# Attention probabilities as fp32 weights: values and a ones column move, and the results are turned back in fp32

**Profiler page.** How to read it: one execution, slowest core, us unless ns; L and a number is a source line. 1 busy time by engine, 2 the same in 40 slices (tenths; PEclk the granted TensorE clock), 3 DMA queues, 4 the chain that set the end, 5 groups by cost and what they waited for, 6 DMA issues and landing times. The chain is left out here.

```text
span 275.3 us, 6493 instructions; the slowest of 8 cores (272.0 to 275.3 us)
## 1 busy us (share of the span) xinstructions
PE 229.4 (83%) x2475; PEld 156.3 (57%) x2475; DVE 191.3 (69%) x534; ACT 170.0 (62%) x404; POOL 110.6 (40%) x194
## 2 busy tenths in 40 slices
PE   0098999999989999898989856878979959978886
PEld 0035666676657877677677733545545434433875
DVE  4547876776467999977777741795996937855664
ACT  4456676776766676444399220648977947888431
POOL 1643000003430004755455510034688998879000
PEclk9999999999999999999999995999997997999999
DMA  3799300000000000000000000000010000000001
GB/s 109 174 279 323 98 2 0 2 0 2 2 2 0 2 1 2 4 2 2 0 2 2 4 8 4 21 0 19 21 38 0 23 0 0 2 1 0 4 2 38
DMA packets 8314, 8.25 MB, mean 30 GB/s; under 512 B 2454, under 2 KB 6614, under 8 KB 8278
## 3 DMA queue, kind: packets, MB, share of 16 engines
q1 hardware_dynamic: 7440, 6.99, 9.1%
q10 hardware_dynamic: 838, 0.79, 1.0%
HBM read 6.73 MB, written 0.26 MB: 25 GB/s over the span
## 5 line engine op out<-in xcount | busy, mean ns | idle before, releaser
L1688 POOL TENSOR_TENSOR probs_lo<-probs,probs_hi 128x512 f16<-128x512 f32 (+3 forms) x48 | 43.7, 918 | 14.4 <-ACT probs_hi L1748 13.3
L1817 DVE TENSOR_REDUCE peak<-att_bank 128x1 f32<-128x512 f32 (+3 forms) x48 | 25.5, 547 | 14.0 <-PE att_bank L1981 12.5
L1747 ACT ACTIVATE probs<-att_bank 128x512 f32<-128x512 f32 (+3 forms) x48 | 23.8, 495 | 10.2 <-PE att_bank L2012 6.2
L732 ACT ACTIVATE off<-gru_bank 128x128 f16<-128x128 f32 x32 | 8.9, 278 | 24.1 <-PE gru_bank L1420 21.1
L1748 ACT ACTIVATE probs_hi<-att_bank 128x512 f16<-128x512 f32 (+3 forms) x48 | 23.7, 494 | 0.0
L1182 PE MATMUL gru_bank<-xT_hi,w_hi 128*128 128x512 f16 x24 | 8.3, 501 | 13.9 <-ACT w_hi L589 13.9
L1978 PE MATMUL att_bank<-k_a,q_a 67*128 67x512 f16 (+3 forms) x48 | 15.9, 340 | 4.5 <-DVE peak L1817 3.1
L1838 DVE RECIPROCAL share<-prob_sums 128x128 f32<-128x128 f32 x16 | 14.7, 936 | 6.3 <-ACT prob_sums L1730 6.2
L2009 PE MATMUL att_bank<-q_a,k_a 97*128 97x512 f16 (+3 forms) x48 | 16.4, 342 | 1.4 <-ACT probs_hi L1748 0.7
L1031 DVE SCALAR_TENSOR_TENSOR off_rh<-gru_bank,by_r 128x128 f16<-128x128 f32 x32 | 9.3, 291 | 11.8 <-PE gru_bank L1230 11.8
L2030 PE MATMUL att_bank<-probs_hi,v_hi 128*128 128x512 f16 (+3 forms) x48 | 16.3, 339 | 0.8 <-POOL probs_lo L1688 0.8
(11 more groups left out here) (348 smaller groups left out, 759.6 us busy)
## 6 DMA issues: line engine op xcount, KB each, us to landing
xT<-in_xT SPq DMA_DIRECT2D x2, 512.0 KB, 8.0
wo_raw<-in_woT SPq DMA_DIRECT2D x2, 512.0 KB, 8.1
w_raw<-in_W ACTq DMA_DIRECT2D x1, 512.0 KB, 10.3
w_raw<-in_W SPq DMA_DIRECT2D x1, 512.0 KB, 4.2
wq_raw<-in_wqT SPq DMA_DIRECT2D x1, 512.0 KB, 6.5
w_raw<-in_w1T SPq DMA_DIRECT2D x1, 512.0 KB, 7.2
w_raw<-in_w2T SPq DMA_DIRECT2D x1, 512.0 KB, 9.6
k_b<-k_a SPq DMA_DIRECT2D x3, 128.0 KB, 2.4
```

Of the source, the lines that this page charges most:

```text
L1688: G.tensor_tensor(tile_view(probs_lo[r], t), tile_view(probs[r], t), tile_view(probs_hi[r], t), ALU.subtract).then_inc(probs_split, 1)
L1747: A(tile_view(probs[r], t), tile, ACT.Exp, scale=SCORE_SCALE)
L1817: V.tensor_reduce(peak[:, c, g, qb:qb + 1], m_bank[turns.index(("max", i)) % 2][:, 0:max_width(i)], AX.X, ALU.max).then_inc(peak_done, 1)
```

**Timings so far.**

| | before |
|---|---|
| time, median of 3 runs | 276.51 us (275.9 to 276.99) |
| profiled execution: own time / span of its slowest core | 277.12 us / 275.3 us |
| TensorE matmul busy | 229.4 us (83%) x2475 |
| VectorE busy | 191.3 us (69%) x534 |
| ScalarE busy | 170.0 us (62%) x404 |
| GpSimd busy | 110.6 us (40%) x194 |
| L1688 GpSimd, low part of the probabilities, x48 | 43.7 us, 918 ns each |
| L1747, L1748 ScalarE, the two exponentials, x48 each | 23.8 and 23.7 us |
| L1838 VectorE, reciprocals of 128x128, x16 | 14.7 us, 936 ns each |
| share of L1688 in the chain that ended last | 7% |

**Computes.**

```python
x = x + attn(gru(x, cond))            # x: (2, 1024, 256)
x = x + ffn(cond2(x, cond))           # top 2 of 8 experts
# attn, 16 query heads, 4 key/value heads, 64 wide
q, k, v = x_pos @ Wq.T, x_pos @ Wk.T, x_tok @ Wv.T     # q turned by a phase
att = q @ k.T / 8 + slope * (i - j), causal
out = softmax(att) @ v                # each 4 query heads share k and v
out = out @ Wo.T
```

**Patch.** The exponential is taken once, in fp32. Each block of 128 (query, head) columns of the probabilities is the weight of one fp32 product, in which the 64 value columns and one column of ones move: the result has queries on the partitions and the sum in column 64. The reciprocal is then 4 numbers per partition. The normalised block is turned back to (head dimension, query) by fp32 products with the identity, two for each block, written into the same bank, and split from there by ScalarE and VectorE. `LAG` is 2, and the output products of all units but the last two are put into the last seven tiles' turns.

```diff
-LAG = 3
+LAG = 2
-        kept.v_hi, kept.v_lo = sb("v_hi", [P, NB, GROUPS, 2 * HD], F16), sb("v_lo", [P, NB, GROUPS, 2 * HD], F16)
+        kept.values = sb("values", [P, NB, GROUPS, HD + 1])
+        kept.ones16 = sb("ones16", [P, GROUPS, HD], F16)
...
+    def by_block(bank):
+        return bank.rearrange("p (b d) -> p b d", b=HALF_NB)
+    def turned(u):
+        return of_unit(u)[:, 0:2 * P].rearrange("p (c q) -> p c q", c=2)
+    SHARE_AT, TURN_AT, HIGH_AT, LOW_AT = LAG + 1, LAG + 3, LAG + 3, LAG + 4
+    def units_at(t, behind):
+        return [u for u in range(UNITS - 1) if last_tile[u] + behind == t]
+    OUTPUTS_FROM = len(tiles) - 7
...
     def run_pool(pool):
-            pool.wait_ge(probs_set, t + 1)
-            if t >= RING:
-                pool.wait_ge(probs_used, t - RING + 1)
-            G.tensor_tensor(tile_view(probs_lo[r], t), tile_view(probs[r], t), tile_view(probs_hi[r], t), ALU.subtract
-                            ).then_inc(probs_split, 1)
-            if g and n in (FIRST_LOW, SECOND_LOW):
-                outputs_low(g - 1, (FIRST_LOW, SECOND_LOW).index(n))
-            elif t >= LATE_FROM:
+            if t >= LATE_FROM:
+                pool.wait_ge(probs_set, t + 1)
                 next(late, None)
...
     def run_act(act):
-            A(tile_view(probs[r], t), tile, ACT.Exp, scale=SCORE_SCALE)
-            A(tile_view(probs_hi[r], t), tile, ACT.Exp, scale=SCORE_SCALE).then_inc(probs_set, 1)
+            A(tile_view(probs[r], t), tile, ACT.Exp, scale=SCORE_SCALE).then_inc(probs_set, 1)
...
-            if g and n == SECOND_PACK:
-                pack(g - 1, 1)
...
+        def att_high(u):
+            act.wait_ge(turned_back, u + 1)
+            A(att_hi[:, u // 2 * 2:u // 2 * 2 + 2, in_queries(u)], turned(u), ACT.Copy).then_inc(att_hi_set, 1)
...
     def run_dve(dve):
+        def normalize(u):
+            sums = by_block(of_unit(u))
+            dve.wait_ge(probs_used, last_tile[u] + 1)
+            V.reciprocal(share[u % 2][:, :], sums[:, :, HD]).then_inc(share_set, 1)
+            dve.wait_ge(share_set, u + 1)
+            if u >= 2:
+                dve.wait_ge(turned_back, u - 1)
+            V.tensor_tensor(att[u % 2][:, :, :], sums[:, :, 0:HD],
+                            share[u % 2][:, :].rearrange("p (b a) -> p b a", a=1).broadcast_to(by_query), ALU.mult).then_inc(att_set, 1)
+        def att_low(u):
+            at = (slice(0, P), slice(u // 2 * 2, u // 2 * 2 + 2), in_queries(u))
+            dve.wait_ge(att_hi_set, u + 1)
+            V.tensor_tensor(att_lo[at], turned(u), att_hi[at], ALU.subtract).then_inc(att_split, 1)
...
     def run_pe(pe):
         def use(t):
-            pe.wait_ge(probs_split, t + 1)
-            dst = o_bank[g % 2][half][:, P * first_block(t):]
-            for i, (p, v) in enumerate(((probs_hi, v_hi), (probs_hi, v_lo), (probs_lo, v_hi))):
-                mm = MM(dst, v[:, kb, g, :], tile_view(p[r], t), start=(kb == 0 and i == 0), stop=True, skip_group_check=True)
+            pe.wait_ge(probs_set, t + 1)
+            dst, first = by_block(o_bank[g % 2][half]), first_block(t)
+            for b in range(first, HALF_NB):
+                mm = MM(dst[:, b, 0:HD + 1], probs[r][:, P * (b - first):P * (b - first + 1)], values[:, kb, g, :],
+                        start=(kb == 0 and b == 0), stop=True, skip_group_check=True)
             mm.then_inc(probs_used, 1)
+        def turn_back(u):
+            pe.wait_ge(att_set, u + 1)
+            of_parity = ident[:, :].rearrange("p (c e i) -> p c e i", c=2, e=2)
+            for b in range(HALF_NB):
+                for e in range(2):
+                    mm = MM(turned(u)[HD * e:HD * (e + 1), :, QW * b:QW * (b + 1)], att[u % 2][:, b, :], of_parity[:, :, e, :],
+                            start=b == 0, stop=True, skip_group_check=True)
+            mm.then_inc(turned_back, 1)
...
         for t in range(len(tiles)):
             score(t)
             take(beside[t])
+            for u in units_at(t, TURN_AT):
+                turn_back(u)
...
             if t >= LAG:
                 use(t - LAG)
+            if t == OUTPUTS_FROM:
+                pe.wait_ge(late_split, 1 + IC)
+            if OUTPUTS_FROM <= t < OUTPUTS_FROM + UNITS - 2:
+                outputs(*divmod(t - OUTPUTS_FROM, 2))
         for t in range(len(tiles) - LAG, len(tiles)):
             use(t)
         pe.wait_ge(late_split, LATE_PARTS)
-        for g in range(GROUPS):
-            outputs(g, 0)
-        for g in range(GROUPS):
-            outputs(g, 1)
+        outputs(GROUPS - 1, 0)
+        turn_back(UNITS - 1)
+        outputs(GROUPS - 1, 1)
```

More of the change, by code:

```diff
@@ L799, in run_dve @@
         V.memset(zeros[:, :], 0.0)
-        V.memset(kept.v_hi[:, :, :, HD:2 * HD], 1.0).then_inc(warm_set, 1)
-        V.memset(kept.v_lo[:, :, :, HD:2 * HD], 0.0)
+        V.memset(kept.ones16[:, :, :], 1.0).then_inc(warm_set, 1)
+        V.memset(kept.values[:, :, :, HD], 1.0)
         V.memset(move[:, :, 0], 0.0)
@@ L1172, in keep_warm @@
             for _ in range(count):
-                MM(bank[0:HD, 0:GROUPS * HD], kept.v_hi[:, 0, 0, HD:2 * HD], kept.v_hi[:, 0, :, HD:2 * HD], start=True, stop=True)
+                MM(bank[0:HD, 0:GROUPS * HD], kept.ones16[:, 0, :], kept.ones16[:, :, :], start=True, stop=True)
         pe.wait_ge(warm_set, 1)
@@ L1503, in attention_phase @@
     ident, ident16, big_ident, ident_by_key = kept.ident, kept.ident16, kept.big_ident, kept.ident_by_key
-    q_a, k_a, v_hi, v_lo = kept.q_a, kept.k_a, kept.v_hi, kept.v_lo
+    q_a, k_a, values = kept.q_a, kept.k_a, kept.values
     q_b, k_b = sb("q_b", [P, GROUPS, NB, REP, QW], F16), sb("k_b", [P, GROUPS, T], F16)
@@ L1514, in attention_phase @@
     probs = [sb(f"probs{i}", [P, 512]) for i in range(RING)]
-    probs_hi = [sb(f"probs_hi{i}", [P, 512], F16) for i in range(RING)]
-    probs_lo = [sb(f"probs_lo{i}", [P, 512], F16) for i in range(RING)]
     table_out = sb("att_table_out", [P, 1])
-    prob_sums = [sb(f"prob_sums{i}", [P, 2, P]) for i in range(2)]
-    share = [sb(f"share{i}", [P, 2, P]) for i in range(2)]
-    att = sb("att", [P, IC, ROWS])
+    by_query = [P, NB // 2, HD]
+    share = [sb(f"share{i}", [P, NB // 2]) for i in range(2)]
+    att = [sb(f"att{i}", by_query) for i in range(2)]
     att_hi, att_lo = sb("att_hi", [P, IC, ROWS], F16), sb("att_lo", [P, IC, ROWS], F16)
@@ L1552, in attention_phase @@
     row_turned, row_set = sem("row_turned"), sem("row_set")
-    scores, probs_set, probs_split, probs_used = sem("scores"), sem("probs_set"), sem("probs_split"), sem("probs_used")
-    sums_packed, share_set = sem("sums_packed"), sem("share_set")
-    att_set, att_hi_set, att_split, last_split = sem("att_set"), sem("att_hi_set"), sem("att_split"), sem("last_split")
+    scores, probs_set, probs_used = sem("scores"), sem("probs_set"), sem("probs_used")
+    share_set, att_set, turned_back, att_hi_set, att_split = sem("share_set"), sem("att_set"), sem("turned_back"), sem("att_hi_set"), sem("att_split")
     y_sums, x1_set, f_set, f_hi_set, f_split = sem("y_sums"), sem("x1_set"), sem("f_set"), sem("f_hi_set"), sem("f_split")
@@ L1576, in attention_phase @@
     parts_before = [sum(PARTS[kind] for kind, _, _ in sides[:j]) for j in range(len(sides) + 1)]
+    lows_before = [sum(PARTS[kind] for kind, _, _ in sides[:j] if kind != "v") for j in range(len(sides) + 1)]
     COPIED = 2
@@ L1583, in bank_before, with emptied @@
         return max((i for i in range(j) if SIDE_BANK[i] == SIDE_BANK[j]), default=None)
+    def emptied(j):
+        return (side_hi, parts_before[j + 1]) if sides[j][0] == "v" else (side_lo, lows_before[j + 1])
     def needs(g, half):
@@ L1604, in attention_phase @@
     turns = before_tiles + [op for ops in beside for op in ops]
-    HALF_USED = [HALF_NB, PER_GROUP]
+    UNITS = 2 * GROUPS
+    last_tile = [max(t for t, (g, half, _) in enumerate(tiles) if 2 * g + half == u) for u in range(UNITS)]
     def max_width(i):
@@ L1619, in tile_view, with of_unit, in_queries @@
         return buffer[:, 0:P * (HALF_NB - first_block(t))]
[L1621 to L1630, removed]
+    def of_unit(u):
+        return o_bank[u // 2 % 2][u % 2]
+    def by_block(bank):
+        return bank.rearrange("p (b d) -> p b d", b=HALF_NB)
+    def in_queries(u):
+        return slice(P * (u % 2), P * (u % 2 + 1))
+    def turned(u):
[4 more added lines that the diff above has]
+    OUTPUTS_FROM = len(tiles) - 7
     def run_sync(sp):
@@ L1650, in run_pool @@
         G = nc.gpsimd
[L1652 to L1656, removed]
         def low_parts():
@@ L1680, in run_pool @@
         for t in range(len(tiles)):
-            r, g, n = t % RING, t // PER_GROUP, t % PER_GROUP
             for op, i in beside[t]:
@@ L1705, in side_high @@
             if kind == "v":
-                A(v_hi[:, 2 * n:2 * n + 2, :, 0:HD], bank[:, :].rearrange("p (a g d) -> p a g d", a=2, g=GROUPS), ACT.Copy,
```

(58 more changed lines are left out.)

**Outcome.** Change in run time: +3.8%.

| | before | after |
|---|---|---|
| time, median of 4 runs | 276.4 us | 286.69 us (286.05 to 287.41) |
| ratio | | 1.0381, 95% interval 1.0336 to 1.0426 |
| profiled execution: own time / span | 277.12 / 275.3 us | 286.52 / 284.4 us |
| TensorE matmul busy | 229.4 us (83%) | 247.2 us (87%) x2747 |
| TensorE share of the chain that ended last | 13% | 33% |

Slower by 10.3 us. The first thing to read is the view of all cores of the kernel after: span and mean granted clock of TensorE.

The account below looks back on a forecast made before the run. The prediction took TensorE alone to bound the attention loop after the change. Its terms, 21 - 8 - 3 - 4 = +6 us, gave 282 us, range 273 to 294, with chances 0.20 faster, 0.10 same, 0.70 slower.

Parts of the forecast that it names:

- TensorE's work would set the loop: Attention loop, 48 tiles: TensorE is nearly full, so GpSimd's relief pays only what TensorE left idle; TensorE's loop work grows 21 us.
- two weight loads of 0.114 us: Value products in the loop: one fp32 product is two loads, 0.23 us, hiding 65 moving columns; 144 take 33 us.
- the lighter way out: Value products: narrow fp32 loads and passes overlap better, 0.08 us a half, 10 us less, ending near 272 us; faster: 0.20.
- the heavier one: Value products: moving fp32 columns do not hide behind the load, adding 10 us and more; no chance of its own given.
- 10 were foreseen: Value products in TensorE's loop: 33 us of fp32 products replace about 23 us of removed products, 10 us more.
- The turns: Turning the blocks back on TensorE: 64 added fp32 products of 64 weight columns at half a load each, 7 us.
- The six groups of outputs in the loop: Six output groups move into the attention loop, under 0.86 us each, adding some 4 us of TensorE issue.
- Idle time given back: TensorE's idle time in the attention loop: about 8 us given back of near 11 us in all.
- The end: Last exponential to 260.89: reciprocals, packing and GpSimd's lag leave, a turn of about 1 us enters; some 4 us shorter.
- 3 us of low clock: TensorE's clock in the attention loop: 3 us lost to the low clock are given back.

**Why the time came out as it did.**

The main cause is TensorE's clock. In seven of the eight executions of the changed kernel one to four of the eight cores had a low mean clock (under 0.975, where the others had 0.980 to 0.988). In the kept traces the clock of such a core falls to 1.2 GHz some 27 us after the first tile's scores and stays there for 17.1 us, which costs 8.5 us; the slowest core is the metric, so 286.7 us is measured instead of the 278.8 us of the one execution in which no core had it. Where the waits of 0.67 to 0.88 us ahead of three of the row products were filled with moving fp16 products, 1 of 32 core executions was low and the time was 279.0 us. The rest, 2 to 3 us over 276.4, is that TensorE's added work is a little more than what its idle time and the clock gave back.

The prediction said that TensorE's work would set the loop: right. On core 0, whose clock held there, TensorE was idle for 3.8 of the 78.3 us between the first and the last tile's scores, its share of the chain that ended last rose from 16% to 31%, and ScalarE's idle time ahead of its exponentials from 10.0 to 33.7 us.

It took an fp32 product for two weight loads of 0.114 us (two halves) behind which the moving columns hide: nearly right. At the full clock 65 columns went out in 0.105 us a half in the tightest stretches and in 0.111 us on average. Widened to 128 columns, the loop of a core whose clock held grew from 78.3 to 80.3 us; cut to 33 columns it took 77.5 us, so the columns are hidden for the most part but not wholly. Neither the lighter way out (0.08 us a half) nor the heavier one (columns that don't hide, 10 us more) came. In the loop of core 0 the value products took 30.5 us after and 22.6 before, with the low clock taken off: 7.9 us more, where 10 were foreseen. The Trainium skill ("TensorE: Matmul & The Clock Gate", LDWEIGHTS (loading the stationary operand)) gives the number of weight columns divided by 1.2 in ns, 107 ns for 128; for fp32 at the full clock the trace agrees (105 ns a half), at the low clock it doesn't (below).

The turns, 7 us foreseen: 0.62 us for each of the seven units in the loop, 4.3 us. (The seven microseconds counted all eight turns, and the eighth once more at the end.) The six groups of outputs in the loop, 4 us foreseen: 0.67 us each, 4.0 us. Idle time given back, 8 us foreseen of 11: the gaps of 0.1 us and more inside the loop of core 0 sum to 10.0 us before and 3.8 us after, 6.3 us. The three stretches of 10 us that were read were more idle than the rest of the loop (6.4 us in 30, which would make 16 us in all), so the 11 us is about right but doesn't follow from them. The end, 4 us foreseen: from the last tile's scores to the end of the span 23.0 us before and 20.1 after, 2.9 us. A new low stretch of 3.4 us lies in that end; cores without it, in the kernel with the filled waits, needed 19.3 to 19.5 us, so the clock took back 0.6 to 0.8 us there. For core 0 with the full clock in the loop this nearly adds up: 7.9 + 4.3 + 4.0 - 6.3 - 3.4 (two low stretches of 3.4 us each at half the pace) = 6.5, and its loop grew by 5.9 us, from 72.4 to 78.3; minus 2.9 at the end, plus 0.5 at the start, 275.9 against 272.4 us.

The step that failed: "3 us of low clock" are given back. It took the low clock for a by-product of idle time, which would go as TensorE filled up. That held in the loop of the cores that weren't hit (3.4 us back, of which the end took 0.6 to 0.8), but in one core or more of nearly each run the clock cost 8.5 us in the loop instead, with TensorE busy 10.00 of 10 us. The kernel before also fell on all eight cores, on core 0 after waits of 1.17 and 0.56 us and again after one of 2.78 us, and was back 3.4 us later each time, with fp16 products of 128 to 512 columns running. The changed kernel has waits of 0.43 and 0.67 us there; where it falls it doesn't come back for 17 us, with value products of 65 fp32 columns among the fp16 scores. Leaving the loads and cutting the columns to 33 made 27 of 32 core executions low, for 75 us in a traced core, at 310.6 us; widening them to 128 gave none of 42 and 280.6 us. And filling the waits with weight loads that move one column left 25 of 48 low at 288.8 us. So neither load nor idle time alone explains it; under the same loads, the number of columns that the products move decides how often the clock falls, and no run here separates what starts the fall from what holds it.

That 282 us was near 286.7 owes something to chance: without the fall the kernel takes 278.8 us, 3 us less than the sum had it, and the fall added 8 us in the core that counts.

Why a given core is hit and its neighbour with the same instructions is not, no run shows; the hit cores change from execution to execution.

**What to carry to other kernels.**

Before replacing wide fp16 products by many narrow fp32 ones, price them by the weight loads (two for each fp32 product) and then ask whether the clock will hold: look at the granted clock of each core and not only at TensorE's busy share. When one core in eight is late at a lower clock and the others agree, try a few wide moving products in TensorE's waits ahead of the place where it falls; here 18 fp16 products of 256 columns, in three waits, were worth 7.7 us.

**What the runs showed of the hardware that was not expected.**

TensorE stayed at 1.2 GHz while busy without a gap for 17.1 us, with 65 fp32 columns a value product; with 33 it stayed there for 75.1 us, with only two gaps, of 0.17 and 0.48 us. The Trainium skill ("TensorE: Matmul & The Clock Gate", What's actually happening) says the gate follows how busy the array has been lately and lists the busy state as 2.4 GHz; read by the busy share alone that would have had these stretches back at the full clock, and the measurement decides against reading it so.

The pace of the fp32 weight loads follows the clock. The same products on core 0 at the full clock and on core 3 at the low one (timeline of the kernel after):

```profile
205.74 0.83 PE L2006 MATMUL att_bank<-values,probs 128*128 128x65 f32 x6
206.40 0.38 PE L1985 MATMUL att_bank<-q_a,k_a 97*128 97x512 f16 x1
```

```profile
217.28 1.91 PE L2006 MATMUL att_bank<-values,probs 128*128 128x65 f32 x8
218.99 0.63 PE L1985 MATMUL att_bank<-q_a,k_a 97*128 97x512 f16 x1
```

The next instruction starts 0.66 us after the first of six halves, 0.110 us each, and 1.71 us after the first of eight, 0.214 us each. The record of one fp32 load lasts 192 ns by the median at the full clock and 333 ns at the low one. With the value products in plain fp16 a load's record is 98 ns, and four of those products, 65 columns each with their loads, took 0.12 us in the chain, 0.03 us each.
